# Epsilon as the bias of ScalarE's square root, an earlier table load, a later split of the second context, and x loaded half by half

## What was changed

The square root takes the variance from `mv` and adds epsilon as its bias, so DVE's addition into `ve` and the semaphore step ahead of it go; epsilon is a tile that DVE sets once. A square root of one column stands ahead of the first W2 product on ACT, so that ACT's table is loaded there. POOL splits the second context and spreads its mask only after the first layer norm has been written. SyncE issues each half of x after the zeros of that half alone, and DVE writes the two blocks of zeros with no wait between them.

```diff
--- before.py
+++ after.py
@@ -244,10 +244,10 @@
         rinv = sb("rinv", [P, 3], F32)
         rr = sb("rr", [P, 3], F32)
         flag = sb("flag", [P, 2], F32)
-        warm = sb("warm", [P, 6], F32)
+        warm = sb("warm", [P, 7], F32)
         st = sb("st", [P, NT, 6], F32)
         mv = sb("mv", [P, NT, 2], F32)
-        ve = sb("ve", [P, NT], F32)
+        eps = sb("eps", [P, 1], F32)
         sd = sb("sd", [P, NT], F32)
         rstd = sb("rstd", [P, NT], F32)
 
@@ -309,7 +309,7 @@
         dve_step = sem("dve_step")
         act_step = sem("act_step")
         ln_var, ln_std, ln_out = sem("ln_var"), sem("ln_std"), sem("ln_out")
-        ao_ready = sem("ao_ready")
+        ao_ready, eps_set = sem("ao_ready"), sem("eps_set")
         ctx_high = sem("ctx_high")
         ctx_split, mask_bias, oT_zero = sem("ctx_split"), sem("mask_bias"), sem("oT_zero")
         ctx_pad, p_pad = sem("ctx_pad"), sem("p_pad")
@@ -349,8 +349,8 @@
             for half in range(2):
                 sp.dma_start(wqkv_in[:, 3 * half:3 * half + 3, :],
                              w_qkv.rearrange("(g p) c -> p g c", p=P)[:, 3 * half:3 * half + 3, :]).then_inc(wqkv_dma[half], 16)
-            sp.wait_ge(pads_zero, 1)
             for k in range(2):
+                sp.wait_ge(pads_zero, k + 1)
                 sp.dma_start(x_sb[HALF * k:HALF * k + N, :, :],
                              x.rearrange("(j k) n c -> k n j c", k=2)[k]).then_inc(x_in, 16)
             sp.dma_start(wp_in[:], w_proj.rearrange("(g p) c -> p g c", p=P)).then_inc(wp_dma, 16)
@@ -509,9 +509,11 @@
             pool.wait_ge(filled, front.at("xT", CC - 1) + 1)
             pool.wait_ge(bproj_dma, 16)
             nc.gpsimd.tensor_tensor(x_sb[:], x_sb[:], bproj[:].unsqueeze(1).to_broadcast([P, NT, C]), ALU.add).then_inc(x_biased, 1)
-            for b in range(2):
-                split_context(b)
-                spread_mask(b)
+            split_context(0)
+            spread_mask(0)
+            pool.wait_ge(ln_out, NT)
+            split_context(1)
+            spread_mask(1)
             for b in (2, 3):
                 split_context(b)
             pool.wait_ge(scored, 1)
@@ -1092,7 +1094,8 @@
 
             def std(k, tiles=slice(0, NT)):
                 act.wait_ge(ln_var, k)
-                nc.scalar.activation(sd[:, tiles], ve[:, tiles], ACT.Sqrt).then_inc(ln_std, 1)
+                act.wait_ge(eps_set, 1)
+                nc.scalar.activation(sd[:, tiles], mv[:, tiles, 1], ACT.Sqrt, bias=eps[:, 0:1]).then_inc(ln_std, 1)
 
             for i in mine("wqkvT"):
                 nc.scalar.mul(wqkvT[:, i % 2, 0, 384 * (i // 2):384 * (i // 2 + 1)],
@@ -1124,6 +1127,7 @@
                 nc.scalar.mul(W2[:, 0, 2 * i:2 * i + 2, :].rearrange("p a b -> p (a b)"),
                               take("W2", i), W_UP).then_inc(emptied_a, 1)
 
+            nc.scalar.activation(warm[:, 6:7], ident[:, 0:1], ACT.Sqrt)
             for i in EARLY_W2:
                 high_W2(i)
                 if i == 0:
@@ -1307,8 +1311,7 @@
                     chained(last)
                 for j in range(tiles.start, tiles.stop):
                     last = nc.vector.bn_aggr(mv[:, j, :], st[:, j, :])
-                chained(last)
-                nc.vector.tensor_scalar(ve[:, tiles], mv[:, tiles, 1], LN_EPS, None, ALU.add).then_inc(ln_var, 1)
+                last.then_inc(ln_var, 1)
 
             def norm_output(src, dst, k, tiles=slice(0, NT)):
 
@@ -1318,9 +1321,10 @@
                     nc.vector.tensor_scalar(dst[:, j, :], src[:, j, :], mv[:, j, 0:1], rstd[:, j:j + 1],
                                             ALU.subtract, ALU.mult).then_inc(ln_out, 1)
 
-            chained(nc.vector.memset(x_sb[32:64, :, :], 0.0))
-            nc.vector.memset(x_sb[96:128, :, :], 0.0).then_inc(pads_zero, 1)
+            for k in range(2):
+                nc.vector.memset(x_sb[HALF * k + 32:HALF * (k + 1), :, :], 0.0).then_inc(pads_zero, 1)
             nc.vector.memset(v_aug[:, :, :, HD:VW], 1.0).then_inc(dve_const, 1)
+            nc.vector.memset(eps[:], LN_EPS).then_inc(eps_set, 1)
 
             for i in mine("wqkvT"):
                 part = slice(384 * (i // 2), 384 * (i // 2 + 1))
```

## The computation

```python
def _layernorm(x, axis=-1, eps=1e-05):
    m = jnp.mean(x, axis=axis, keepdims=True)
    v = jnp.var(x, axis=axis, keepdims=True)
    return (x - m) / jnp.sqrt(v + eps)
...
# x: (8, 56, 256), ctx: (8, 1500, 128), mask: (8, 1500), 16 query heads, 64 experts of 96, 6 chosen
x = _layernorm(x + attn(x, w_qkv, w_proj, b_proj))        # relu(q), relu(k), no softmax
x = _layernorm(x + xattn(x, ctx, mask, Wq, Wk, Wv, Wo))   # softmax attention over ctx
x = _layernorm(x + ffn(x, gate_w, bias, w_gate, w_up, w_down, ws_gate, ws_up, ws_down))
```

## The kernel as it stood

| | |
|---|---|
| time, median of 3 runs | 457.64 us (455.84 to 457.72) |
| profiled execution: time / span | 455.56 us / 453.7 us |
| PE busy | 420.8 us (93%) |
| DVE busy | 352.0 us (78%) |
| ACT busy | 278.3 us (61%) |
| POOL busy | 65.5 us (14%) |
| chain that ended last | PE 59%, DVE 18%, DMA 7%, ACT 7%, DMA issue of SyncE 5% |

### One profiled run, no edit

The page is one execution under the profiler, slowest core; times in us unless marked ns, Lnnn a source line. Parts: engine busy times, 40 slices in busy tenths (PEclk is TensorE's granted clock), DMA queues, the critical chain, the costliest instruction groups (busy, mean ns, idle before and its releaser), DMA issues.

```text
span 453.7 us, 7685 instructions
## 1 busy us (share of the span) xinstructions
PE 420.8 (93%) x2820; PEld 243.2 (54%) x2820; DVE 352.0 (78%) x677; ACT 278.3 (61%) x375; POOL 65.5 (14%) x60
## 2 busy tenths in 40 slices
PE   7998998679999998999999999999988999999991
PEld 4697554234445554455555455555775555555551
DVE  4598658999999879899999998889588555555434
ACT  4545746968959749968769888767533333333240
POOL 6255430010050050060050010000310000000000
PEclk9999999999999999999999999999999999999997
DMA  8954221999979999999999999989998999999201
GB/s 235 382 153 117 82 68 24 198 191 201 196 151 201 171 181 210 220 209 191 210 199 192 167 211 187 172 165 185 223 292 194 214 252 273 251 212 250 48 1 40
DMA packets 234765, 83.03 MB, mean 183 GB/s; under 512 B 194472, under 2 KB 234216, under 8 KB 234472
## 3 DMA queue, kind: packets, MB, share of 16 engines
q1 hardware_dynamic: 234490, 82.31, 90.3%
q10 hardware_dynamic: 238, 0.23, 0.1%
HBM read 33.83 MB, written 0.46 MB: 76 GB/s over the span
## 4 chain that ended last, share of the span: by engine, by line
PE 59%; DVE 18%; DMA 7%; ACT 7%; SPq 5%; issue 3%; DVEq 0%; ACTq 0%
PE ps L790 9%; DVE ra L1449 8%; DVE ra L1424 6%; DMA ra<-ra 6%; PE ps L1004 5%; PE ps L1031 5%; PE ps L962 5%; PE ps L735 4%; PE ps L753 3%; PE ps L755 3%; PE ps L754 3%; PE ps L1015 3%; SPq L393 3%; PE ps L802 2%; ACT ra L1163 2%
## 5 line engine op out<-in xcount | busy, mean ns | idle before, releaser
L1449 DVE SCALAR_TENSOR_TENSOR ra<-ra,rr 128x1500 f16<-128x1500 f32 x56 | 106.6, 1904 | 6.9 <-DMA ra<-ra 4.0
L1154 ACT ACTIVATE ra<-ra,nm 128x1500 f32<-128x1500 f32 x56 | 86.5, 1545 | 31.4 <-DVE nm L1424 31.4
L790 PE MATMUL ps<-ra,c 128*128 128x448 f16 x504 | 103.2, 353 | 2.3 <-DMA ra<-ra 1.7
L1424 DVE CUSTOM_DVE_ANT_0 ra<-ps,rb 128x1500 f32<-128x1500 f32 x56 | 96.3, 1720 | 5.9 <-PE ps L755 4.1
L1163 ACT ACTIVATE ra<-ra,rr 128x1500 f16<-128x1500 f32 x56 | 86.0, 1535 | 13.4 <-issue 12.0
L790 PEld LDWEIGHTS ps<-ra,c 128*128 128x128 f16 x504 | 48.3, 98 | 46.9 <-issue 3.7
L753 PE MATMUL ps<-rb,rc 128*128 128x500 f16 x168 | 63.0, 375 | 6.1 <-DVE nm L1424 3.8
L755 PE MATMUL ps<-rb,rc 128*128 128x500 f16 x168 | 62.8, 374 | 0.0
L754 PE MATMUL ps<-rb,rc 128*128 128x500 f16 x168 | 62.8, 374 | 0.0
L1247 ACT ACTIVATE rb<-ps 128x96 f32<-128x96 f32 x32 | 8.0, 250 | 51.8 <-PE ps L1004 51.8
L497 POOL CAST c<-rb 128x1536 f16<-128x1536 f32 x8 | 11.7, 1463 | 134.4 <-DMA rb<-in_ctx 103.4
(11 more groups left out here) (197 smaller groups left out, 572.2 us busy)
## 6 DMA issues: line engine op xcount, KB each, us to landing
ra<-in_L_ffn_w_gate SPq DMA_DIRECT2D x6, 768.0 KB, 6.5
ra<-in_L_ffn_w_up SPq DMA_DIRECT2D x6, 768.0 KB, 9.6
ra<-in_L_ffn_w_down SPq DMA_DIRECT2D x6, 768.0 KB, 11.1
rb<-in_ctx SPq DMA_DIRECT2D x16, 256.0 KB
ra<-in_L_xattn_Wq SPq DMA_DIRECT2D x1, 2048.0 KB, 11.2
ra<-in_L_xattn_Wo SPq DMA_DIRECT2D x1, 2048.0 KB, 17.5
ra<-ra SPq DMA_TRANSPOSE x124, 4.2
rb<-in_ctx SPq DMA_DIRECT2D x8, 192.0 KB
```

The source lines that it names most:

```text
L790: last = nc.tensor.matmul(o, c16[:, (g // 2) % 4, ch, t, :], PT[:, ph, t, cols], start=(t == 0 and ch == 0 and ph == 0), stop=(t == KT - 1 ...
L1154: nc.scalar.activation(sc[:, n % 3, :], sc[:, n % 3, :], ACT.Exp, bias=nm[:, n % 3:n % 3 + 1], scale=-1.0, accum_out=rs[:, n % 3:n % 3 + 1 ...
L1424: nc.vector.tensor_tensor_reduce(out=sc[:, n % 3, :].rearrange("p (k s) -> p k s", s=KB), in0=ps[:, NB * (n % 2):NB * (n % 2 + 1), 0:KB], ...
L1449: nc.vector.scalar_tensor_tensor(PL[:, m % 2, 0:SK], sc[:, m % 3, :], rr[:, m % 3:m % 3 + 1], PH[:, m % 2, 0:SK], ALU.mult, ALU.subtract). ...
```

## Timing with the edit

Change in run time: -0.42%.

The changed kernel took 455.4 us (median of 20 runs, 454.14 to 457.03), the kernel before 456.7 us (median of 20 runs). The ratio is 0.9958, with a 95% interval of 0.9943 to 0.9973: 1.2 to 2.6 us less, 1.9 us in the middle. (The two medians are 1.3 us apart, which lies inside that interval too.) The prediction was 455.9 us, which is 1.7 us less than the 457.64 us that it took as the time before.

The account below looks back on a forecast made before the run. The prediction took PE's idle 1.26 us at the first layer norm as the gain and its limit; with 0.2 us for the last norm and 0.2 us for x, 1.7 us off 457.64 gives 455.9 us, range 454.3 to 457.4.

Parts of the forecast that it names:

- PE's idle 1.26 us would go and be the limit: First layer norm: PE's 1.26 us wait before transposing the norm's output is the gain and its limit, carrying to first score tiles.
- the later split only be a price: POOL's second split moves from 36.5 to about 42.5 us; the third and fourth context follow some 6 us later.
- everything behind it: First layer norm: what follows the square root, which starts at about 40.62 instead of 41.91 us, comes about 1.29 us sooner.
- beside POOL's work: First layer norm: how the forecast described DVE's 0.68 us addition of epsilon, which the change removes.
- The last norm, forecast 0.2 us: Last norm: dropping the addition saves 0.17 us and a step, together 0.2 us.
- The second norm, forecast as nothing: Second norm: its two parts run beside PE's work, so nothing was counted for them.
- The loads of x, forecast 0.2 us: Start: halves of x issued about 1.2 and 0.6 us sooner, but DMA engines over 90% busy from 3 us; 0.2 us counted.
- The price on POOL, forecast as nothing: Fourth split cast at 62.4 instead of 56.47 us, done near 67, before POOL's next task at about 68.7; nothing should wait.
- The other way that the forecast named: Later fourth split: fifth context's load holds up SyncE's queue and first transposes of P; costs 2 to 3 us, giving 458.8 us.

## Review

### Why the time came out near the forecast, and what the forecast had wrong

**The main cause.** The kernel is 1.9 us faster (1.2 to 2.6), and the one large term found in the traces is that PE no longer idles 1.26 us ahead of its transposes of the first norm's output. Removing that idle time takes two parts at once: the square root's table loaded while ACT waits for the first W2 product, and POOL's second split and mask kept off the norm's outputs. With these two alone, the epsilon still added by DVE and x loaded as before, the kernel took 455.66 us beside 457.38 us, ratio 0.9962 (0.9945 to 0.9978). The table alone gave a ratio of 0.9995, the later split alone 0.9983 with an interval that holds 1, and the table with the bias but without the later split 1.0008.

**The sum, and the luck in it.** The forecast was 1.26 + 0.2 + 0.2 = 1.7 us less. The traces show 1.35 us at the first norm, 0.11 and 0.10 us at the second and the last, nothing for the loads of x, and 0.41 us lost near 30 us: 1.15 us, just under the interval of 1.2 to 2.6 us. What lies between that and the middle of the interval is not accounted for. So that 1.7 us lies inside is in part luck, and so is that 455.9 us lies close to the 455.4 us measured, since the time before that it started from (457.64 us, three runs) was 0.9 us above the median of 20. And it was luck that the large term came out at all: the split that it needs was in the change, but the forecast had it there only as a price.

**That PE's idle 1.26 us would go and be the limit: right in size.** From PE's start on the W2 products to its start on the transposes it took 4.88 us before and 3.53 us after, 1.35 us less. It carried as far as forecast: to the first score tile 28.86 us became 27.47 us.

**That the table and the dropped addition would bring it, and the later split only be a price: this step failed.** The forecast had the square root start 1.29 us sooner and "everything behind it" with it. With exactly that, table and bias and the split left where it was, the kernel took 456.75 us beside 456.75 us. The square root was early and the norm's outputs were not: two of the four took 0.78 and 1.60 us instead of 0.41, each ending 0.15 us behind an instruction of POOL, and PE idled 1.48 us. In the kernel before the norm's outputs began at 42.36 us, when POOL's mask (41.21 to 42.65 us) was nearly over, so the collision hardly showed. Moved 1.3 us forward alone, they fall on POOL's subtraction and mask. The 0.68 us of the addition, that was 0.17 us elsewhere, was the hint: it ended at 41.15 us, with POOL's subtraction at 41.12 us. The forecast noted it as "beside POOL's work" and did not ask which instructions behind it would meet the same.

The kernel before shows that they do. In the first part of its second norm the same instruction meets two memsets of POOL:

```profile
321.75 0.95 POOL L530 MEMSET ra<- 128x1024 f16 x1 [9.26 <-DVE ra L1449]
322.23 0.62 DVE L1318 TENSOR_SCALAR x<-x_sb,mv,rstd 128x256 f32<-128x256 f32 x1
322.64 0.67 POOL L530 MEMSET ra<- 128x512 f32 x1
322.77 0.69 DVE L1318 TENSOR_SCALAR x<-x_sb,mv,rstd 128x256 f32<-128x256 f32 x1
```

The memsets end at 322.70 and 323.31 us, the two outputs at 322.85 and 323.46 us, 0.15 us behind them; the third output, with POOL idle, took 0.39 us.

The Trainium skill, page "SBUF — State Buffer", section "Who interferes with whom", says that VectorE's one-tensor instructions such as `tensor_scalar` can take the port pair shared with GpSimd, and that whichever comes second then blocks until the first is done. The traces agree: 0.78 and 1.60 us beside POOL, 0.41 us without it. In all of these it was DVE that waited; none shows POOL waiting. It also says that an instruction of VectorE with at most one input in SBUF and outside the two-port modes does not contend; here DVE's low halves of W2, one input in PSUM and one in SBUF, ran at the same pace beside POOL's cast in the changed kernel (four in 2.48 us from 43.16 us; before, with POOL idle, four in 2.47 us).

**The last norm, forecast 0.2 us: it gave 0.10 us.** The addition's 0.17 us and its step went (1.06 to 0.96 us from aggregates to outputs), but the square root with a tile as its bias took 0.30 us instead of 0.20. The Trainium skill, page "ScalarE: Activation LUTs", section "What ACT_TABLE_LOAD costs", gives about 93 ns for each operand of ScalarE that is a pointer to one value per partition; the traces agree, with 0.08 to 0.09 us (206 ns became 289 ns at the first norm, 205 ns became 297 ns at the last).

**The second norm, forecast as nothing: 0.11 us.** Its last tile is on the chain before the experts (the variance, epsilon, square root from 336.52 to 337.13 us before, 0.61 us; 337.05 to 337.55 us after, 0.50 us).

**The loads of x, forecast 0.2 us: nothing.** The first half was issued 1.18 us sooner, the second 0.47 us, not 0.6. Alone they gave a ratio of 1.0000 (0.9983 to 1.0018), and the change without them 0.9963 against 0.9958 with them. PE took Wk at 10.15 and 10.50 us in the two kernels with the earlier halves, and between 9.81 and 11.16 us in the six that load x as before. So the moment of issue did not set that time. It fits that the DMA engines were over 90% busy from 3 us on.

**The price on POOL, forecast as nothing: right.** The fourth split ended at 68.50 us, not 67, and POOL still waited 0.87 us for the first score tile. The other way that the forecast named, a later load of the fifth context that holds up transposes of P, is not seen either. From the 22nd to the last score tile the four kernels with the later split moved by +1.07, -0.55, +2.24 and +0.50 us against the kernel before, the three other kernels with the split left where it was by +0.77, +0.98 and -0.37 us, one execution each: the two groups overlap.

**What was not in the sum: 0.41 us lost near 30 us.** In the three kernels with the bias (the change, the change without the halves of x, and table with bias) DVE's fourth low half of M starts 0.36 to 0.40 us late, and PE waits about 0.25 us behind it; in the five others it doesn't. The kernel before, then the kernel after:

```profile
28.74 2.07 PE L661 MATMUL ps<-rc,ra 128*64 128x132 f32 x32
...
33.44 1.09 PE L672 MATMUL ps<-ident,rc 128*128 128x128 f32 x8
```

```profile
29.16 2.07 PE L663 MATMUL ps<-rc,ra 128*64 128x132 f32 x32
...
30.39 0.69 DVE L1365 SCALAR_TENSOR_TENSOR ra<-ps,ra 128x512 f16<-128x512 f32 x1 [0.40 <-PE ps L663]
...
34.27 1.09 PE L674 MATMUL ps<-ident,rc 128*128 128x128 f32 x8 [0.25 <-DVEq L1380]
```

From the first to the last of these PE lines it is 4.70 us before and 5.11 us after; 5.10 us in the two other kernels with the bias, and 4.69 or 4.70 us in the four others without it. In the kernel after, the chain that ends last runs through DVE from 30.39 to 34.2 us. These 0.41 us are more than the bias wins at the three norms together (0.10, 0.11 and 0.10 us), and it fits that the kernels with and without the bias measured the same. What causes it is open: the instruction waits for nothing that the change touches. The three kernels share one more instruction on DVE ahead of it, which sets the epsilon tile near 3.3 us; whether that matters was not tested.

**Behind the front the gain is kept, under noise of its own.** The first score tile ended on PE at 69.32 us instead of 69.87 us, and DVE's score tiles stayed 0.55 us ahead, without change, for the first 22 of 56 tiles. In this one execution it was then lost: the 23rd tile came 0.15 us sooner than before and the last 0.52 us later. The views of waits of DVE from 110 to 320 us, after and then with the halves of x put back (engine line <- what: us in total, times, longest us):

```profile
DVE ra L1453 <- DMA ra<-ra: 5.9, 4, 3.4
```

```profile
DVE ra L1453 <- DMA ra<-ra: 3.9, 4, 2.3
```

The same stretch of the kernel before has 4.0 us of this wait for the transposes of P. With the halves of x put back, which end at 8 us, it is 3.9 us and the last tile comes 1.65 us sooner than in the kernel before. The later split alone had 6.0 us of it in its profiled execution, but also a median below that of before. So single executions differ here by more than the change is worth, and only the medians of many runs carry the verdict. The later split may yet be worth something here by itself: in each of three pairs of kernels that differ by it alone (with no other part, with the table, with table and bias) the middle of the measured gain is 0.5 to 0.8 us above what the distance gives. No interval resolves that, and no stage of the traces shows it.

### What to carry to other kernels

Before moving an instruction of DVE forward, look at what POOL does at its new place, not at its old one: an instruction of DVE that takes longer than its twins and ends just behind POOL's is a sign of a wait even where its row shows no idle time. Parts of a change that measure as nothing one by one can still be the change: the table load and the later split gave 0.9995 and 0.9983 alone and 0.9962 together. And a table load belongs where its engine waits anyway, which the bracket on ACT's row (3.82 us) shows.

### What the runs showed of the hardware that was not expected

- The wait of DVE for POOL is inside the instruction's duration and not in its idle time: 0.62, 0.69, 0.78, 1.16 and 1.60 us for an instruction of 0.41 us, each ending 0.15 us after POOL's. It happens against POOL's subtraction of two SBUF tensors, its one-tensor mask and its memsets alike. The addition of epsilon, four elements per partition, is held as well (0.68, 0.37 and 0.26 us instead of 0.17, ending 0.03 us after POOL's subtraction).
- Not every instruction of DVE is held. In the kernel with table and bias the aggregates (0.38 us for four) and the reciprocal (0.18 us) ran during POOL's subtraction (39.20 to 42.30 us) and took what they took in the changed kernel with POOL idle.
- A bias that is a tile costs a square root of four elements 0.08 to 0.09 us.
- A table load of 1.28 us cost ACT that time and no more: in the kernel before it began 0.01 us after the W2 product's record ended, and the square root 0.02 us after the load.
- The halves of x, the first issued 1.18 us sooner, reached PE no sooner: 8.29 and 8.51 us in the two kernels with the earlier issue, 7.87 to 8.55 us in the six others, with the DMA engines over 90% busy from 3 us on.
